# The last two attention steps of a routed feed-forward layer interleaved, with a handful of smaller reorderings

**Profile.** The page is one execution under the profiler, slowest core; times in us unless marked ns, Lnnn a source line. Parts: engine busy times, 40 slices in busy tenths (PEclk is TensorE's granted clock), DMA queues, the critical chain, the costliest instruction groups (busy, mean ns, idle before and its releaser), DMA issues. The chain is left out here.

```text
span 858.4 us, 14128 instructions
## 1 busy us (share of the span) xinstructions
PE 796.0 (93%) x3968; PEld 655.0 (76%) x3968; DVE 574.9 (67%) x1049; ACT 473.4 (55%) x1620; POOL 538.6 (63%) x547
## 2 busy tenths in 40 slices
PE   5999987999999999999999999999977799878997
PEld 4888865887787788788788888787865677766786
DVE  4545456688688688688688688688677587664522
ACT  4554446656656656656656656656643265553440
POOL 2333355676776776776776776776856297554880
PEclk9999997999999999999999999999998799999999
DMA  6566563222322322332322332332345655312520
GB/s 220 198 211 203 184 211 99 62 86 61 98 86 61 98 86 60 98 86 60 98 87 59 98 89 58 98 88 59 93 135 171 209 191 189 118 34 90 199 96 25
DMA packets 85002, 97.66 MB, mean 114 GB/s; under 512 B 8113, under 2 KB 48177, under 8 KB 84977
## 3 DMA queue, kind: packets, MB, share of 16 engines
q1 hardware_dynamic: 84400, 95.52, 36.7%
q0 software_dynamic: 576, 1.84, 0.6%
HBM read 63.77 MB, written 17.30 MB: 94 GB/s over the span
## 5 line engine op out<-in xcount | busy, mean ns | idle before, releaser
L1049 ACT ACTIVATE p_row<-s_row,neg_max 128x128 f32<-128x128 f32 x256 | 100.0, 395 | 73.7 <-DVE neg_max L1332 73.7
L875 POOL TENSOR_TENSOR wp_lo<-raw,wp_hi 128x2048 fp32r<-128x2048 f32 (+1 forms) x24 | 104.1, 4344 | 49.7 <-ACT wp_hi L941 49.6
L799 POOL TENSOR_TENSOR p_row<-p_row,p_inv 128x512 f32<-128x512 f32 x64 | 66.8, 1044 | 107.1 <-DVE p_inv L1347 107.1
L1725 PE MATMUL b_y<-wo_hi,oT_hi 128*128 128x512 f32 x256 | 107.2, 419 | 6.2 <-DVE oT_lo L1236 5.6
L1727 PE MATMUL b_y<-wo_hi,oT_lo 128*128 128x512 f32 x256 | 101.3, 396 | 0.0
L1726 PE MATMUL b_y<-wo_lo,oT_hi 128*128 128x512 f32 x256 | 101.1, 395 | 0.0
L1725 PE MATMUL b_q<-wq_hi,xT_hi 128*128 128x512 f32 x248 | 97.6, 394 | 0.0
L1727 PE MATMUL b_q<-wq_hi,xT_lo 128*128 128x512 f32 x248 | 97.3, 392 | 0.0
L1726 PE MATMUL b_q<-wq_lo,xT_hi 128*128 128x512 f32 x248 | 97.2, 392 | 0.0
L941 ACT ACTIVATE oT_hi<-b_o 128x512 fp32r<-128x512 f32 x64 | 38.3, 599 | 100.6 <-PE b_o L1727 98.6
L831 POOL TENSOR_TENSOR pT_lo<-raw,pT_hi 128x512 fp32r<-128x512 f32 x62 | 80.8, 1304 | 0.3 <-ACT pT_hi L941 0.3
(11 more groups left out here) (304 smaller groups left out, 2215.4 us busy)
## 6 DMA issues: line engine op xcount, KB each, us to landing
raw<-raw SPq DMA_DIRECT2D x248, 64.0 KB, 2.1
cx<-in_ctx_dram SPq DMA_DIRECT2D x16, 256.0 KB, 2.7
raw<-in_L_xattn_Wq_dram SPq DMA_DIRECT2D x16, 256.0 KB, 2.8
raw<-in_L_xattn_Wo_dram SPq DMA_DIRECT2D x16, 256.0 KB, 3.3
v_store<-v_out SPq DMA_DIRECT2D x16, 256.0 KB, 3.4
k_store<-k_out SPq DMA_DIRECT2D x16, 256.0 KB, 2.0
xr<-in_x_dram SPq DMA_DIRECT2D x16, 256.0 KB, 3.2
k_raw<-k_store SPq DMA_DIRECT2D x16, 256.0 KB, 2.8
```

The lines of the kernel that those rows point to most:

```text
L799: pool.tensor_tensor(p_row[:], p_row[:], per_head(p_inv, S), ALU.mult).then_inc(p_normed, 1)
L875: pool.tensor_tensor(wp_lo[n % NSLOT][:, part, :], raw[RAW_OF[n]][:, part, :], wp_hi[n % NSLOT][:, part, :].bitcast(fp32), ALU.subtract).t ...
L1049: e = act.activation(place, row, ACT.Exp, bias=neg_max[:, h:h + 1], accum_out=p_sum[:, h:h + 1])
L1725: pe.matmul(dst, left[0], right[0], start=start, stop=False)
```

**Starting point.**

| what | value |
| --- | --- |
| median of three runs | 859.6 us (857.96 to 860.68) |
| the profiled execution | 860.1 us |
| span of the profile | 858.4 us |
| TensorE busy (matmuls) | 796.0 us, 93% |
| VectorE busy | 574.9 us, 67% |
| GpSimd busy | 538.6 us, 63% |
| ScalarE busy | 473.4 us, 55% |
| mean granted clock | 0.981 |
| GpSimd's low part of a whole weight piece (128x2048, some of half that width), 24 of them | 4344 ns mean |
| GpSimd's low part of a 128x512 tile, 62 of them | 1304 ns mean |

**Computes.**

```python
def xattn(h, ctx):                       # h = layernorm(x), per sequence
    q, k, v = h @ Wq + bq, ctx @ Wk + bk, ctx @ Wv + bv      # 16, 4 and 4 heads of 128
    q, k = rmsnorm(q, qn_w), rmsnorm(k, kn_w)                # per head
    p = softmax(q @ k.T / sqrt(128) + mask)
    return (p @ v) @ Wo
def ffn(h):                              # h = layernorm(x + xattn)
    scores = h @ w_router
    idx = sort(top_k(scores, 16))                            # 16 of 128 tokens a sequence
    x = h[idx]                                               # 256 rows
    n = rms_norm(x, ln1_w)
    q, kk, v = rope(n @ wq + bq), rope(n @ wk + bk), n @ wv + bv   # 16, 8, 8 heads
    x1 = x + softmax(causal(q @ kk.T / sqrt(128))) @ v @ wo
    h2 = rms_norm(x1, ln2_w)
    y = x1 + silu(h2 @ w_gate) * (h2 @ w_up) @ w_down        # 2048 inner features
    g = sigmoid(scores[idx])
    h[idx] = g * y + (1 - g) * x
    return h
x = x + xattn(layernorm(x), ctx);  x = x + ffn(layernorm(x))
```

**Change tried.** Feed-forward attention: the last step (n = 3) gets banks and softmax tiles of its own (`query_banks`, `score_banks`, `prob_banks`, `scores_of`), and `f_max`, `f_sum` and `f_inv` become double. TensorE turns and scores step 3 before it turns and mixes the probabilities of step 2; the output product of step 1 is put between, and the two output blocks of steps 2 and 3 are interleaved. The order on ScalarE, VectorE and GpSimd follows. The blend of the attention output with the gate reads PSUM directly, ahead of the MLP, in place of two ScalarE copies and a later blend. The two norms' square roots on GpSimd stand ahead of a weight piece, and each weight piece's low part on GpSimd is made in two or four instructions instead of one.

Start of the first layer: the keys of sequence 0 are fetched into `v_lo` ahead of the last stores of keys and values, and split earlier; TensorE waits for fewer of the query weights' low parts before the second query projection. Loop: VectorE's `p_turn` stands ahead of the statistics of the next sequence's x, and `x_moments` one place later. The helpers left out below take the banks from the functions shown, with the same arithmetic.

```diff
@@ -291,6 +291,14 @@
         attn_row = h_sel
         base = [by_cos, by_sin]
 
+        def scores_of(n):
+            return (proj[0], proj[1], by_cos) if n == FQ - 1 else fs
+
+        def mixed_of(n):
+            views = [t[:].rearrange("p j c t -> p (j c t)").rearrange("p (h t) -> p h t", h=QUAD)
+                     for t in (hT_hi, hT_lo)] if n == FQ - 2 else [foT_hi[:], foT_lo[:]]
+            return views
+
 
         banks = {n: ctx.enter_context(nc.psum_tensor(n, [P, W], fp32))
                  for n in ("b_q", "b_qT", "b_pT", "b_o", "b_y", "b_xT")}
@@ -305,6 +313,15 @@
         early_proj = [b_q, b_y, b_s2]
         f_T, f_T2, f_S, f_O = b_qT, b_pT, b_s, b_o
         f_W = [b_xT, b_s2]
+
+        def query_banks(n):
+            return (b_q, b_y) if n == FQ - 1 else (f_T, f_T2)
+
+        def score_banks(n):
+            return (b_q, b_y, f_O) if n == FQ - 1 else (f_S, f_T2, f_T)
+
+        def prob_banks(n):
+            return (b_q, b_y, f_S) if n == FQ - 1 else (f_T, f_T2, f_S)
 
 
         const_made = sem("const_made")
...
                 eng.wait_ge(s, n)
 
 
+        OUTPUTS = [(n, j) for n in range(FQ - 2) for j in range(NJ)]
+        OUTPUTS += [(FQ - 2, 0), (FQ - 1, 0), (FQ - 2, 1), (FQ - 1, 1)]
+
+        def outputs_until(n, j):
...
             store_k(NB - 2)
             spread(bq_row[:, W:NH * HD], bq[W:NH * HD]).then_inc(kv_bias_loaded, 16)
 
-            def load_k(b):
-                sp.dma_start(k_raw[:], k_store[bass.ds(b * P, P), :]).then_inc(k_loaded, 16)
-
             def load_v(b):
                 sp.dma_start(v_raw[:], v_store[bass.ds(b * P, P), :].rearrange("(j d) n -> d j n", j=4)
                              ).then_inc(v_loaded, 16)
 
 
...
             sp.dma_start(mask[:], attn_mask.rearrange("a s t -> (a s) t")).then_inc(const_loaded, 16)
             load_v(0)
             sp.wait_ge(x_normed, 1)
@@ -776,9 +801,9 @@
                 pool.wait_ge(x_mean, b + 1)
                 rsqrt(mv[:, 1:2], rstd[:], eps_ln[:], x_eps, x_rstd, b + 1)
 
-            def k_low(b):
+            def k_low(b, src=k_raw[:]):
                 pool.wait_ge(kT_hi_done, b + 1)
...
             kv_batch(NB - 1)
             q_norm(0)
+            k_low(0, v_lo[:].bitcast(fp32))
             weights_over(pool)
-            k_low(0)
 
             def gather_rows(j):
...
@@ -871,10 +896,10 @@
             def split_low(n):
 
                 pool.wait_ge(piece_hi, n + 1)
-                part = slice(0, 2 if n < NSLOT else 4)
-                pool.tensor_tensor(wp_lo[n % NSLOT][:, part, :], raw[RAW_OF[n]][:, part, :],
-                                   wp_hi[n % NSLOT][:, part, :].bitcast(fp32),
-                                   ALU.subtract).then_inc(piece_lo_pool, 1)
+                for c in range(2 if n < NSLOT else DC):
+                    last = pool.tensor_tensor(wp_lo[n % NSLOT][:, c, :], raw[RAW_OF[n]][:, c, :],
+                                              wp_hi[n % NSLOT][:, c, :].bitcast(fp32), ALU.subtract)
+                last.then_inc(piece_lo_pool, 1)
 
...
             for n in range(FQ):
                 if n < FQ - 1:
                     split_low(split_early(n))
                 for piece in split_late(n):
                     split_low(piece)
-                for i, (heads, col) in enumerate(SCORE_TILES):
-                    pool.wait_ge(f_inverted, 3 * n + i + 1)
-                    pool.tensor_tensor(
-                        fs[i][:].rearrange("p (h t) -> p h t", h=heads),
-                        fs[i][:].rearrange("p (h t) -> p h t", h=heads),
-                        f_inv[:, col:col + heads].unsqueeze(2).to_broadcast([P, heads, W // heads]),
-                        ALU.mult).then_inc(f_normed, 1)
+                normalise(n)
             split_low(split_early(FQ - 1))
 
             pool.wait_ge(f_roped, NJ * (FK + FQ))
+            pool.wait_ge(fp_turned, 3 * FQ)
             for j in range(NJ):
                 pool.indirect_dma_start(base[j][:], None, out_rows,
                                         bass.IndirectOffsetOnAxis(ap=row_idx[j][:, 0:1], axis=0)
                                         ).then_inc(gathered_base, 16)
-            split_low(P_MLP + 2)
             for j in range(NJ):
                 row_rsqrt(NJ + j)
+            split_low(P_MLP + 2)
             split_low(P_MLP + 3)
...
                 if last:
                     act.wait_ge(k_squared, NB)
                     squares(0)
+                    act.wait_ge(k_projected, NB)
+                    k_high(0, v_lo[:].bitcast(fp32))
                 act.wait_ge(head_loaded[par], 32 * nth)
                 copy(wq_hi[:, :, bass.ds(b * HD, HD)], wq_raw[par]).then_inc(w_hi, 1)
                 copy(wo_hi[:, bass.ds(b, 1), :], wo_raw[par].unsqueeze(1)).then_inc(w_hi, 1)
...
             weights_over(act)
-            k_high(0)
 
             def attend(b, first, last):
...
-            for n in range(FQ):
-                for j in range(NJ):
-                    act.wait_ge(fq_turned, NJ * n + j + 1)
-
-                    wait(act, f_scored, 3 * n)
-                    copy(fqT_hi[:, j].rearrange("p h t -> p (h t)"), (f_T, f_T2)[j][:]
-                         ).then_inc(fq_hi_done, 1)
...
+            for n in range(FQ - 1):
+                queries_high(n)
                 if n > 0:
                     probs_high(n - 1)
-                if n < FQ - 1:
-                    split_high(split_early(n))
+                split_high(split_early(n))
                 if n > 0:
                     mixed_high(n - 1)
                 for piece in split_late(n):
                     split_high(piece)
-                for i, (heads, col) in enumerate(SCORE_TILES):
...
-                if n == FQ - 1:
-                    split_high(split_early(n))
+                if n == FQ - 2:
+                    queries_high(FQ - 1)
+                score_exps(n)
                 if n == 0:
                     for j in range(NJ):
                         v_high_rows(PROJECTIONS.index(("v", 1)), j)
+            score_exps(FQ - 1)
+            probs_high(FQ - 2)
+            mixed_high(FQ - 2)
+            split_high(split_early(FQ - 1))
             probs_high(FQ - 1)
             mixed_high(FQ - 1)
-            split_high(P_MLP + 2)
-            for j in range(NJ):
-                act.wait_ge(x2_made, j + 1)
-                row_squares(NJ + j, x2_row[j][:])
-            for j in range(NJ):
-                h_high(NJ + j)
-            for j in range(NJ):
-                copy(attn_row[j][:], f_W[j][:]).then_inc(attn_copied, 1)
-            split_high(P_MLP + 3)
             act.wait_ge(g_dotted, NJ)
             act.activation(g_exp[:], g_dot[:], ACT.Exp, scale=-1.0).then_inc(g_exped, 1)
+            act.wait_ge(x2_made, 1)
+            row_squares(NJ, x2_row[0][:])
+            split_high(P_MLP + 2)
+            act.wait_ge(attn_done, outputs_until(FQ - 2, NJ - 1))
+            h_high(NJ)
+            act.wait_ge(x2_made, 2)
+            row_squares(NJ + 1, x2_row[1][:])
+            h_high(NJ + 1)
+            split_high(P_MLP + 3)
             for m in range(FI):
                 for j in range(NJ):
                     act.wait_ge(gated, NJ * m + j + 1)
@@ -1456,13 +1498,11 @@
                     if first and i == 1:
                         dve.wait_ge(w_hi, 2 * NB)
                         dve.wait_ge(w_lo, 2 * NB)
+                    if not (first and i == 0) and not (last and i == NQUAD - 1):
+                        p_turn(t - 1)
                     if i == 0 and not last:
                         x_statistics(b + 1)
                         dve.wait_ge(x_stats, b + 2)
-                    if not (first and i == 0) and not (last and i == NQUAD - 1):
-                        p_turn(t - 1)
-                    if i == 0 and not last:
-                        x_moments(b + 1)
                     if last and i == 0:
                         dve.wait_ge(kT_hi_done, NB)
                         dve.wait_ge(kT_lo_done, NB)
@@ -1475,6 +1515,8 @@
                     if i == NQUAD - 1 and not first and not last:
                         rank(b - 1)
                     s_mask(t)
+                    if i == 0 and not last:
+                        x_moments(b + 1)
                     if i == 2 and not first:
                         x1_moments(b - 1)
                     s_sum(t)
...
+            o = PROJECTIONS.index(("q", FQ - 1))
+            queries_low(FQ - 2)
+            take_rows(o, 0)
+            probs_low(FQ - 3)
+            take_rows(o, 1)
+            mixed_low(FQ - 3)
+            mask_scores(FQ - 2, 0)
+            mask_scores(FQ - 2, 1)
+            queries_low(FQ - 1)
+            mask_scores(FQ - 2, 2)
+            invert(FQ - 2, 0)
+            invert(FQ - 2, 1)
+            mask_scores(FQ - 1, 0)
+            invert(FQ - 2, 2)
+            mask_scores(FQ - 1, 1)
+            mask_scores(FQ - 1, 2)
+            invert(FQ - 1, 0)
+            probs_low(FQ - 2)
```

(171 more changed lines are left out.)

92 lines of the change are left out of this document (43 added, 49 removed).

**Forecast.** The prediction took TensorE to bound the kernel, busy 472.31 of 480 us in the loop. Its terms, 6 (end of attention) + 2 (loop) + 2 (start) = 10 us off 859.6 us, gave 849.6 us, range 845 to 856 us.

**Effect.** The edit saved 3.0% of the run time.

The changed kernel takes 833.84 us (median of four runs, 832.61 to 834.65) against 859.42 us before: a ratio of 0.9702, with a 95% interval of 0.968 to 0.9723. That is 25.6 us faster, where the prediction had 10 and a range of 845 to 856 us. The profiled execution has a span of 831.4 us, 27.0 us under the span of before.

A forecast was written before the change was run, and what follows sets the result against it.

The forecast's parts named there:

- The direction: Whole kernel: faster by over 0.3%, chance 0.88; within 0.3%, 0.07; slower, 0.05.
- booked 2 us: Loop: transpose ahead of the statistics uses VectorE's wait for x; half of TensorE's 4.4 us wait put down as gained.
- 4.5 us out of two kinds of wait of TensorE: End of feed-forward attention: about 4.5 us back of 4.4 + 1.7 us, waits for low parts of probabilities and queries.
- 1.5 us out of the wait of 1.7 us for the norm's first row: Normalised row: about 1.5 us back through six more matmuls behind output block 0 and GpSimd's earlier square root.
- the 6 of the forecast: End of feed-forward attention: 6 us in all, about 4.5 us from the low parts and about 1.5 us from the row.
- the square root's new place: Norm: GpSimd's square root ahead of a weight piece, counted within the about 1.5 us gained for the row.
- only as a cost: GpSimd's low parts: four instructions of 1.30 us cost 5.2 us for each whole piece instead of under 4.7 us.
- The danger named: MLP pieces come late and stores wait behind the first keys' fetch: 10 us eaten, about 862 us; slower has chance 0.05.
- its own half microsecond for each of 20 pieces: MLP: each of 20 pieces late by half a microsecond, eating the 10 us gain, for about 862 us.
- Forecast were 2 us: Start: earlier keys and a narrower wait for weights give back 2 of 9.3 us idle between 104 and 145 us.

**Why the prediction was wrong.**

The direction was right and the size was not: 10 us were forecast and 25.6 us measured (833.84 against 859.42 us).

**The main cause of the measured gain is the loop, and there the sum failed.** The prediction took the idle time that the windows of the kernel before record for TensorE in the loop, 7.7 us of 480, as all that could be had, and booked 2 us. With the loop's new order alone, the kernel took 845.12 us against 858.98, which is 13.9 us of the 25.6. In the changed kernel the order is worth about as much: with GpSimd's whole pieces put back it took 838.46 us, and with the old loop order put back as well 853.73, 15.3 us more. The mechanism: in each sequence VectorE stood before the statistics of x for 1.43 us (18.0 us for 12 sequences) with the block transpose and the whole score chain queued behind. The mask, the sum and the maximum came late, then the low parts of the mixed output and of the queries in the next step, and TensorE missed them. Putting the transpose into that wait brings the mask 0.62 us forward. When x was instead loaded one step earlier, with VectorE's old order, the wait vanished and the kernel took 844.82 us: the same gain without the reordering. With the old loop order and whole pieces put back into the changed kernel, all that is left of the change gave 5.3 us (853.73 against 858.98), and the short instructions 4.6 us on top of the rest: 13.9 + 5.3 + 4.6 = 23.8 us of the 25.6.

**Why the idle time hid it.** Only 0.35 us of one sequence's loss were marked as a wait on TensorE. By the starts of the matmuls, the transposes ahead of the output product took 0.74 us instead of 0.35, and the last output matmul 0.75 us instead of 0.23: 0.91 us lost in that step. Over the whole loop's window the recorded idle time fell from 7.69 to 0.17 us and the "busy" time of the same matmuls from 472.31 to 465.33 us. About half of what was to be had stood in the profile as busy. A sequence took 32.1 us before and 31.0 us after; the block durations of an undisturbed step add up to 30.9 us.

**The end of the attention was sized about right, in part by luck.** Forecast were 4.5 us out of two kinds of wait of TensorE, for the low parts of the probabilities (4.4 us) and of the queries (1.7 us), and 1.5 us out of the wait of 1.7 us for the norm's first row. From the first scores to the transpose of that row, which takes in all of them, it was 79.82 us before and 74.76 after: 5.1 us against the 6 of the forecast. The waits for the queries (1.66 us) and for the row (1.69 us) did go. Those for the probabilities hardly did: the three of the last three steps were 4.4 us and are 3.5 us. What made up for it are two waits that the forecast did not name, 1.5 us for the mixed output's low part and 0.8 us for the softmax. No run takes the parts of this reordering one by one.

**The norm and the first MLP piece gave 3.1 us more, and it takes two parts of the change together.** The short GpSimd instructions alone, on the kernel before, left this stage at 27.91 us (28.50 before); the reordering with whole pieces left it at 28.42, the whole kernel then taking 838.46 us. The reordering has a gain and a loss there. TensorE's first MLP projection of 12 matmuls took 4.26 us before, after waits of 1.7 and 2.0 us and at a granted clock of 0.64; it took 2.82 us after, behind one wait of 1.6 us and at 1.00. But the square root now stands ahead of a weight piece, so that GpSimd's piece meets VectorE's second norm row: 0.74 us in the kernel before, with GpSimd idle beside it, 5.03 us beside a whole piece, with a new wait of TensorE of 2.8 us, and 1.77 us beside short instructions, with no wait. The forecast counted the square root's new place as a gain and left this hold out.

**The short GpSimd instructions had the wrong sign in the argument.** The prediction had them only as a cost: 5.2 us for a piece instead of under 4.7. GpSimd did get longer (548.3 us busy, 538.6 before), but its busy time was not on the path. What it blocks was: VectorE's low part of the third weight piece, 1.23 us when free, took 3.43 us beside a GpSimd instruction of 2.39 us and took 2.31 us beside a short one. The Trainium skill says in "SBUF — State Buffer", section "SBUF: two separate sides", that VectorE with two SBUF inputs and a GpSimd instruction that reads SBUF take one shared port pair as a lock, and that the loser blocks. The rows agree for a single GpSimd instruction: VectorE's lasts somewhat less than the sum of both. The blend of the next paragraph was held far longer than one. In the changed kernel the short instructions are worth 4.6 us; in the two traces, which differ by 5.3 us, 1.6 us of it is the clock of one projection.

**The danger named was real, in another place.** The prediction saw a slow end in pieces that come late, at 862 us; its own half microsecond for each of 20 pieces takes 849.6 only to 859.6. Alone, the short instructions did make the kernel slower, 869.59 us. Together with the new loop order its executions fell into two groups, 839.71 to 846.28 and 854.58 to 857.51 us, and in a trace of the second a blend over two SBUF tiles, 0.74 us when free, took 16.55 us beside 13 short GpSimd instructions in a row. With the blend moved ahead of the MLP and fed from PSUM, as the change has it, the four executions ended at 844.96 us at most. That the same held blend makes the 869.59 us of the short instructions alone is likely and not shown: the one trace there is of the short kind, with the two blends at 1.62 and 1.77 us.

**The start gave nothing that can be shown.** Forecast were 2 us. To the first output product it was 144.25 us before and 142.85 us after, but the kernels with an untouched start, the one before among them, took 142.5 to 144.3 us, and those with the new one 141.3 to 142.9. The first scores started at 123.6 us instead of 126.4, but the first mix then held TensorE for 2.4 us instead of 1.5; the wait at the scores of the third step is 3.4 us in both.

**The projections, 3.2 us, are explained in part.** The shorter hold of VectorE brings the choice of rows 1.1 us forward (TensorE waited 2.84 us for it before, 1.70 after). Most of the rest is the clock: one projection of 12 matmuls took 4.30 us before, at a granted clock of 0.64, and 2.82 us after at 1.00. With the short instructions alone, on the kernel before, the same projection fell the other way and took 5.27 us at 0.50; with the new loop order besides, TensorE waited 1.73 us ahead of it, as in the changed kernel, and it still took 4.10 us. Which projection meets the slow clock is not something that these runs control.

**What to carry to other kernels.**

On a pipelined TensorE, take the loss from the starts of the matmuls, against the same block in a step that nothing holds; recorded idle time missed half of it here. An in-order engine that waits for a DMA passes that wait to everything queued behind, so put work that is ready into it, or issue the load a step earlier: either gave 14 us. Before judging a change of GpSimd's instruction sizes, look for VectorE instructions that are longer than their kind and see what GpSimd was doing: short instructions release VectorE sooner at one place and can starve it at another. And when a reordering moves a long GpSimd instruction, see which VectorE instruction it comes to stand beside.

**What was unexpected of the hardware.**

A VectorE instruction that GpSimd holds up does not always get its turn between two GpSimd instructions. A blend over two SBUF tiles was held for 16.55 us beside 13 of them in a row; in an execution of a kernel that differs only in the loop's order, two such blends beside short ones took 1.62 and 1.77 us. Why it gets its turn in one and not in the other stays open. VectorE instructions that read one operand from PSUM, in the same stretches, took their usual 0.68 us. A `tensor_scalar` of two elements per partition in SBUF was held as well: 4.62 us in the kernel before, beside a GpSimd piece.
